# Reading back early-sent rows for expert 0 in place of half of its one-hot products

**Trace summary.** One profiled execution on the slowest core, in us unless ns is written; L12 is line 12 of the kernel. 1 busy time (PEld: TensorE's weight loads), 2 busy tenths in 40 slices (PEclk: granted clock), 3 DMA queues, 4 the chain that ended last, 5 costly groups with the idle time before them and its releaser, 6 DMA issues.

```text
span 453.2 us, 8116 instructions
## 1 busy us (share of the span) xinstructions
PE 431.5 (95%) x3284; PEld 369.5 (82%) x3284; DVE 258.3 (57%) x558; ACT 219.8 (48%) x367; POOL 94.7 (21%) x91
## 2 busy tenths in 40 slices
PE   1999999999999999999999979999999999999993
PEld 1568878877788687899889779898897998998972
DVE  3778984378553878872653732836437146255370
ACT  4777666444354432354643714737337155354470
POOL 1089832132001000052100460030300300201001
PEclk9999999999999999999999989999999999999998
DMA  7875180000000009994999999999897696830000
GB/s 257 266 215 159 18 250 1 0 0 2 1 1 0 2 13 405 390 368 119 345 404 390 409 396 344 407 404 390 320 387 278 235 340 250 309 120 20 1 0 29
DMA packets 46303, 93.41 MB, mean 206 GB/s; under 512 B 3442, under 2 KB 3588, under 8 KB 46261
## 3 DMA queue, kind: packets, MB, share of 16 engines
q1 hardware_dynamic: 42679, 84.49, 51.9%
q0 software_dynamic: 2592, 6.47, 4.4%
q10 hardware_dynamic: 990, 1.84, 1.3%
HBM read 82.57 MB, written 10.99 MB: 206 GB/s over the span
## 4 chain that ended last, share of the span: by engine, by line
PE 94%; DMA 1%; issue 1%; DVE 1%; ACT 1%; POOL 0%; SPq 0%; ACTq 0%; POOLq 0%
PE ps_s L997 35%; PE ps_p L997 32%; PE ps_t L997 23%; PE ps_t L1052 2%; DMA raw<-in_w_tok 1%; PE ps_t L1151 1%; PE ps_p L1206 1%; PE ps_t L1066 1%; DVE wout_lo L743 1%; ACT xt L581 0%; POOL out L563 0%; ACT wtok_hi L588 0%; ACT wout_hi L694 0%; DVE hm_lo L743 0%; DVE xTe L926 0%
## 5 line engine op out<-in xcount | busy, mean ns | idle before, releaser
L997 PE MATMUL ps_s<-xTe,ring 128*128 128x150 f32 x1024 | 136.4, 293 | 3.4 <-issue 2.7
L997 PEld LDWEIGHTS ps_s<-xTe,ring 128*128 128x128 f32 x1024 | 133.4, 191 | 6.0 <-issue 6.0
L743 DVE TENSOR_TENSOR wout_lo<-ring,wout_hi 128x512 fp32r<-128x512 f32 x128 | 84.3, 689 | 24.3 <-ACT wout_hi L694 23.9
L694 ACT ACTIVATE wout_hi<-ring 128x512 fp32r<-128x512 f32 x128 | 78.6, 626 | 9.5 <-PE ps_t L997 3.4
L704 ACT ACTIVATE hmT<-ps_s 128x600 f32<-128x600 f32 x32 | 21.5, 671 | 107.4 <-PE ps_s L997 107.4
L743 DVE TENSOR_TENSOR hm_lo<-hmT,hm_hi 128x512 fp32r<-128x512 f32 x32 | 22.1, 691 | 78.5 <-ACT hm_hi L698 78.5
L997 PE MATMUL ps_t<-wout_hi,hm_hi 128*128 128x512 f32 x128 | 51.7, 404 | 0.5 <-DVE wout_lo L743 0.5
L997 PE MATMUL ps_t<-wout_lo,hm_hi 128*128 128x512 f32 x128 | 50.0, 391 | 0.0
L997 PE MATMUL ps_t<-wout_hi,hm_lo 128*128 128x512 f32 x128 | 49.9, 390 | 0.0
L558 POOL DMA_INDIRECT out<-eorow,to_idx x8 | 8.1, 1015 | 147.3 <-DVE eorow L966 73.9
L997 PEld LDWEIGHTS ps_t<-wout_hi,hm_hi 128*128 128x128 f32 x128 | 24.0, 188 | 8.6 <-DVE wout_lo L743 3.4
(11 more groups left out here) (168 smaller groups left out, 715.9 us busy)
## 6 DMA issues: line engine op xcount, KB each, us to landing
ring<-in_wi SPq DMA_DIRECT2D x32, 1024.0 KB, 14.1
ring<-in_wout SPq DMA_DIRECT2D x32, 1024.0 KB, 14.2
xt<-in_x SPq DMA_DIRECT2D x8, 480.0 KB, 4.3
xs_rows<-vsb SPq DMA_DIRECT2D x8, 301.2 KB, 5.1
raw<-in_w_tok SPq DMA_DIRECT2D x4, 512.0 KB, 7.0
out<-h SPq DMA_DIRECT2D x8, 240.0 KB
h_rows<-h SPq DMA_DIRECT2D x8, 240.0 KB
xrow<-xs_rows ACTq DMA_DIRECT2D x6, 300.0 KB, 7.2
```

The costliest lines, as they stand in the source:

```text
L694: nc.scalar.activation(wouts[0][:, n % WB], ring[s][:, n % 4], ACT.Copy).then_inc(wo_hi, 1)
L743: return nc.vector.tensor_tensor(lo, src, hi.bitcast(F32), ALU.subtract)
L997: return nc.tensor.matmul(o, a, b, start=first, stop=last, **kw)
```

**Starting point.**

- median of three runs: 454.24 us (453.81 to 456.7)
- the profiled execution: 454.98 us, span 453.2 us
- TensorE matmul busy: 431.5 us, 95% of the span
- VectorE, ScalarE, GpSimd busy: 57%, 48%, 21%
- chain that ended last, TensorE's share: 94%
- granted TensorE clock, mean: 0.994
- front ends, expert 0 starts: 202.7 us, 203.3 us

**Task.**

```python
logits = tokens @ gate_weight.T
probs = softmax(logits); top1 = argmax(logits)
mask = one_hot(top1, E)
ranks = cumsum(mask, axis=0) - 1
mask = mask * (ranks < C)                      # C = 150 slots per expert
weight = mask * probs
dispatch = einsum('tec,th->ech', sec_mask, tokens)   # slot c of expert e gets its token
hmid = gelu(einsum('ech,ehi->eci', dispatch, wi))
eout = einsum('eci,eih->ech', hmid, wo)
out  = h + einsum('tec,ech->th', combine_weights, eout)
```

**Change tried.** Sends of tiles 0 to 3 come earlier in the order. GpSimd then waits until all four have landed, loads expert 0's 150 slots from DRAM into `xr0` (in the place of the front's `bcst`), and holds the sends of tiles 4 to 7 until that load has landed. A new TensorE step `early` turns these rows by products with an identity matrix and opens the sum in `ps_s`; the one-hot matrices and products are made for tiles 4 to 7 only and add to it. The sort keys of all steps are drawn up anew; the lines below show those near the change.

```diff
@@ PLAN @@
-    "dispatch": (201.06, 207.82, 208.81, 210.79, 211.78, 213.06, 214.05, 215.04,),
+    "dispatch": (None, None, None, None, 209.13, 210.17, 211.50, 212.77,),
+    "early": (206.98,),
-    "gate": (163.68, 166.50, 172.02, 185.68, 193.23, 200.07, 202.22, 209.80,),
+    "gate": (165.47, 168.00, 174.01, 181.56, 192.93, 198.74, 201.38, 208.14,),
-    "index": (201.70, 209.19, 214.05,),
+    "index": (189.55, 208.35, 213.21,),
-    "pick": (189.28, 204.40, 211.59,),
+    "pick": (183.92, 202.89, 209.81,),
-    "place": (199.11, 208.10, 213.33,),
+    "place": (189.24, 207.26, 211.81,),
-    "project": (123.77, 151.45, 159.35, 167.49, 179.57, 187.16, 194.22, 203.21,),
+    "project": (120.18, 150.65, 158.55, 171.22, 178.77, 186.86, 194.41, 202.37,),
-    "rank": (197.50, 206.64,),
-    "rank_base": (206.00,),
-    "rank_last": (212.77,),
+    "rank": (186.32, 205.80,),
+    "rank_base": (205.16,),
+    "rank_last": (211.21,),
-    "send": (204.66, 206.00, 207.34, 208.68, 211.85, 213.19, 214.53, 216.31,),
+    "send": (191.81, 193.15, 194.49, 195.83, 212.07, 213.41, 214.75, 219.51,),
-    "t_turn": (132.48, 157.52, 166.01, 179.08, 186.67, 197.01, 199.58, 207.33,),
+    "t_turn": (131.68, 156.72, 168.99, 178.28, 185.83, 193.92, 199.73, 206.49,),
-    "v": (52.94, 63.53, 66.32, 98.91, 111.24, 114.47, 120.54, 173.01,),
+    "v": (52.14, 62.73, 65.52, 98.11, 110.44, 113.23, 122.97, 161.34,),
-    "weigh": (203.86, 211.05, 215.51,),
+    "weigh": (191.01, 211.27, 215.37,),
...
+        xr0 = nc.alloc_sbuf_tensor_at("xr0", [CH, 2, C], F32, offset=bcst_at)
...
@@ GpSimd, step "send" @@
                     if i == 0:
                         pool.wait_ge(z_out, Z_COUNT)
+                    if i == HALF:
+                        pool.wait_ge(xr0_in, 16)
                     if i == NT - 1:
                         pool.wait_ge(scat, 16 * i)
                     pool.indirect_dma_start(
                         out=xs_dram, out_offset=bass.IndirectOffsetOnAxis(ap=dst_idx[:, i:i + 1], axis=0),
                         in_=rows[:, i], in_offset=None).then_inc(scat, 16)
+                    if i == HALF - 1:
+
+                        pool.wait_ge(scat, 16 * HALF)
+                        pool.dma_start(xr0[:], xs_row[0, 0]).then_inc(xr0_in, 16)
@@ VectorE, step "place" @@
-                    for t in range(first, end):
+                    for t in range(max(first, HALF), end):
                         at0 = E * (t - first)
                         nc.vector.tensor_scalar(oh0[:, t], cst[0:TT, CO_SLOT:CO_SLOT + CAP], r2[:, at0:at0 + 1],
                                                 r0[:, at0:at0 + 1], ALU.is_equal, ALU.mult).then_inc(oh0_rdy, 1)
@@ TensorE @@
+                elif step == "early":
+
+                    pe.wait_ge(xr0_in, 16)
+                    pe.wait_ge(s_sb, HPB * NT)
+                    for k in range(KC):
+                        for c in range(2):
+                            mm(ps_s[:, k, c * CH:(c + 1) * CH], xr0[:, c, k * P:(k + 1) * P], ident[0:CH, 0:CH], c == 0, False,
+                               skip_group_check=True)
                 elif step == "dispatch":
 
-                    pe.wait_ge(oh0_rdy, i + 1)
+                    pe.wait_ge(oh0_rdy, i - HALF + 1)
                     pe.wait_ge(t_norm, i + 1)
-                    if i == 0:
-                        pe.wait_ge(s_sb, HPB * NT)
                     for k in range(KC):
-                        ins = mm(ps_s[:, k, 0:CAP], rows[:, i, k * P:(k + 1) * P], oh0[:, i], i == 0, i == NT - 1,
+                        ins = mm(ps_s[:, k, 0:CAP], rows[:, i, k * P:(k + 1) * P], oh0[:, i], False, i == NT - 1,
                                  skip_group_check=True)
```

More of the change, by code:

```diff
@@ L57 @@
 PLAN = {
[L58 to L68, removed]
-    "bias": (13.10,),
[L70 to L75, removed]
-    "dispatch": (201.06, 207.82, 208.81, 210.79, 211.78, 213.06, 214.05, 215.04,),
@@ L77 @@
-    "embed": (17.14, 26.93, 33.96, 40.26, 46.56, 57.07, 90.95, 101.70,),
-    "embed_b": (22.69, 30.08, 37.47, 43.77, 49.79, 60.30, 93.76, 106.27,),
-    "gate": (163.68, 166.50, 172.02, 185.68, 193.23, 200.07, 202.22, 209.80,),
[L80 to L89, removed]
-    "index": (201.70, 209.19, 214.05,),
-    "kq": (78.61, 83.77, 88.41, 94.33, 138.40, 143.63, 148.91, 154.19,),
-    "ksum": (75.55, 82.87, 85.53, 93.43, 136.28, 140.75, 146.03, 151.31,),
+    "aT_hi": (47.85, 57.19, 59.96, 62.99, 106.42, 108.96, 119.44, 120.44,),
@@ new lines @@
+    "aT_lo": (49.78, 60.64, 61.36, 66.60, 108.17, 111.96, 120.34, 125.70,),
+    "a_norm": (44.62, 52.53, 56.50, 60.90, 78.45, 105.73, 111.41, 118.75,),
+    "a_rec": (39.29, 51.23, 54.63, 60.22, 71.90, 93.50, 110.73, 118.07,),
+    "a_root": (38.74, 50.25, 53.91, 59.67, 69.86, 91.65, 105.27, 117.52,),
+    "a_stats": (37.32, 48.22, 51.65, 58.27, 67.74, 70.76, 103.87, 116.12,),
+    "a_turn": (45.76, 55.29, 59.06, 62.29, 105.03, 108.26, 117.56, 119.74,),
+    "att_hi": (117.82, 127.56, 155.24, 168.74, 176.80, 184.35, 191.45, 199.21,),
@@ new lines @@
+    "att_lo": (118.72, 128.46, 156.14, 169.64, 177.70, 185.72, 193.39, 200.11,),
+    "attend": (116.02, 125.76, 153.44, 166.46, 175.00, 182.55, 189.65, 197.20,),
+    "bc": (103.69, 164.13,),
+    "bias": (13.10,),
+    "bias_add": (22.94,),
+    "bias_mid": (16.60,),
+    "bias_sum": (19.13,),
+    "den": (96.47, 157.21,),
+    "den_copy": (98.40, 158.81,),
+    "den_inv": (99.71, 159.78,),
+    "dispatch": (None, None, None, None, 209.13, 210.17, 211.50, 212.77,),
+    "early": (206.98,),
+    "embed": (16.34, 24.68, 33.52, 39.46, 46.20, 56.27, 90.15, 100.90,),
@@ new lines @@
+    "embed_b": (21.89, 28.19, 36.67, 42.61, 49.35, 59.50, 92.96, 105.47,),
+    "gate": (165.47, 168.00, 174.01, 181.56, 192.93, 198.74, 201.38, 208.14,),
+    "gate_copy": (169.03, 169.27, 177.35, 183.66, 196.91, 201.25, 202.63, 212.51,),
+    "gate_mean": (55.73,),
+    "gate_mid": (56.84,),
+    "gb": (30.98, 32.07,),
+    "gb_copy": (32.61, 33.42,),
+    "h_affine": (34.37, 42.55, 46.46, 55.25, 60.38, 67.81, 100.92, 113.17,),
+    "h_norm": (29.97, 38.05, 45.31, 53.22, 57.83, 66.86, 99.97, 112.22,),
@@ L93 @@
+    "h_rec": (29.29, 35.59, 44.07, 49.36, 57.13, 66.18, 99.29, 111.54,),
+    "h_root": (27.91, 34.11, 42.85, 48.49, 54.89, 64.65, 98.11, 110.99,),
+    "h_stats": (24.94, 31.24, 39.72, 45.66, 52.79, 62.55, 96.01, 108.89,),
+    "index": (189.55, 208.35, 213.21,),
+    "kq": (77.79, 82.33, 88.25, 93.53, 137.55, 142.83, 148.11, 153.39,),
+    "ksum": (76.17, 79.45, 87.35, 92.63, 135.48, 139.95, 145.23, 150.51,),
     "mask": (
-        113.18, 113.88, 114.58, 115.28, 120.80, 121.50, 122.20, 122.90, 130.40, 131.10, 131.80, 132.50, 157.78,
@@ L95 @@
-        158.95, 159.65, 160.35, 172.47, 173.17, 173.87, 174.57, 179.34, 180.04, 180.74, 181.44, 186.24, 186.94,
-        187.64, 188.58, 194.04, 194.74, 195.44, 196.38,
-    ),
-    "near": (192.46, 205.76, 212.89,),
-    "pick": (189.28, 204.40, 211.59,),
-    "place": (199.11, 208.10, 213.33,),
-    "project": (123.77, 151.45, 159.35, 167.49, 179.57, 187.16, 194.22, 203.21,),
-    "q_div": (106.09, 106.81, 107.53, 108.25, 167.09, 167.81, 168.53, 169.25,),
+        112.68, 113.38, 114.08, 114.78, 121.06, 121.76, 122.46, 123.16, 129.30, 130.00, 130.70, 131.40, 156.98,
@@ L103 @@
+        157.68, 158.38, 159.08, 171.48, 172.18, 172.88, 173.58, 178.54, 179.24, 179.94, 180.64, 186.44, 187.14,
+        187.84, 188.54, 194.11, 194.81, 195.51, 196.21,
+    ),
+    "near": (185.28, 204.25, 212.77,),
+    "pick": (183.92, 202.89, 209.81,),
+    "place": (189.24, 207.26, 211.81,),
+    "project": (120.18, 150.65, 158.55, 171.22, 178.77, 186.86, 194.41, 202.37,),
+    "q_div": (105.29, 106.01, 106.73, 107.45, 165.73, 166.45, 167.59, 168.31,),
     "qk": (
-        69.11, 72.47, 75.11, 77.75, 80.39, 83.03, 85.67, 88.31, 129.84, 132.97, 135.61, 138.25, 140.89, 143.53,
@@ L105 @@
-        146.17, 148.81,
+        68.31, 71.67, 74.31, 76.95, 79.59, 82.23, 84.87, 87.51, 129.04, 132.17, 134.81, 137.45, 140.09, 142.73,
+        145.37, 148.01,
     ),
     "qk_elu": (
-        74.81, 77.63, 79.76, 82.15, 84.79, 87.43, 90.07, 92.71, 135.54, 137.42, 140.01, 142.65, 145.29, 147.93,
-        150.57, 153.21,
+        74.01, 76.81, 78.71, 81.35, 83.99, 86.63, 89.27, 91.91, 134.74, 136.57, 139.21, 141.85, 144.49, 147.13,
+        149.77, 152.41,
     ),
     "qk_exp": (
-        72.01, 75.83, 78.26, 80.65, 83.29, 85.93, 88.57, 91.21, 132.74, 135.92, 138.51, 141.15, 143.79, 146.43,
@@ L113 @@
-        149.07, 151.71,
-    ),
-    "rank": (197.50, 206.64,),
-    "rank_base": (206.00,),
-    "rank_last": (212.77,),
-    "residual": (126.82, 154.50, 164.29, 170.63, 182.62, 190.62, 197.27, 206.26,),
-    "scores": (109.50, 118.80, 128.10, 155.78, 170.28, 177.34, 183.94, 191.49,),
-    "send": (204.66, 206.00, 207.34, 208.68, 211.85, 213.19, 214.53, 216.31,),
-    "tT_copy": (135.28, 164.93, 167.75, 179.83, 187.42, 197.76, 201.32, 208.08,),
```

(60 more changed lines are left out.)

**Estimate beforehand.** The prediction took TensorE to bound the kernel around the change, up to the first expert. From 454.2 us it took off 3.1 us of products and added 2.1 us of waiting: 453.2 us, between 450.6 and 456.6.

**Effect.** Run time went up by 0.73%.

The changed kernel took 460.01 us against 455.15 us (medians of seven runs each). The ratio is 1.0073, 95% interval 1.0044 to 1.0102, or 3.3 us slower; it is not the quotient of the two medians, which lie 4.9 us apart, and the same holds for the ratios of the experiments. The mean granted TensorE clock of the changed kernel's seven runs has a median of 0.981; 60 runs of the kernel before, taken beside the experiments, have 0.992. The profiled execution of the changed kernel was its shortest (456.48 us, span 454.7 us, clock 0.988), so its trace shows the causes but not their full size.

The account below looks back on a forecast made before the run.

Parts of the forecast that it names:

- Four tiles of one-hot products go, 4.2 us, and 1.05 us of products come: TensorE ahead of expert 0: 4.2 us of products removed, eight products turning 75 rows added at 1.05 us, gain about 3.1 us.
- Every product removed is worth its time, since TensorE bounds the stretch: Front up to the first expert: TensorE's products run almost unbroken, so removing them gains their time if the replacing answer has come.
- The new order costs nothing by itself: Front's new order of steps: the sum held no term for it, only 3.1 us gained and 2.1 us added.
- The read-back is about 2 us late: Ahead of the read-back's products: round trip about 9.5 us against 7.4 us left from the fourth send, TensorE waits about 2 us.
- A late read-back costs its wait: TensorE at the read-back's products: lateness adds only the waiting time, 2.1 us in the sum.
- The experts' phase just moves along: From expert 0 on: the phase shifts with the front's end, with no gain or loss of its own.
- The prediction's worst case: Scatter and read-back share full DMA queues and need 13 us, TensorE stands 5.6 us, kernel takes 456.7 us; no separate chance given.

**Why the prediction was wrong.**

The prediction was 453.2 us, between 450.6 and 456.6; the kernel took 460.0 us, outside that range. By the ratio that is 0.73% or 3.3 us more than before (the medians are 4.9 us apart), where a gain of 1 us had been forecast.

**The main cause.** TensorE's granted clock. The change opens pauses of 0.66 and 1.1 us within ten microseconds at the end of the front, and in the profiled execution the clock fell behind each to its lower level, 1.2 GHz, for three to four microseconds. The median of the mean granted clock went from 0.992 to 0.981; 1.1% of 455 us is an estimated 5.0 us, as much as the whole loss. What shows it is that the time falls when work is added. With the read-back's products moved so that nothing waits for the read-back, but with the two pauses still there, the kernel took 1.0058 of the time before at a clock of 0.98. One thrown-away product of 384 columns in the second pause made it 0.9995 (clock 0.990), one in each pause 0.9960 (clock 0.992). The Trainium skill, in "TensorE: Matmul & The Clock Gate", section "What's actually happening", says that the throttled clock is the default and that activity releases it; the trace agrees, with passes 0.43 us apart behind a pause and 0.23 us elsewhere. Not every fall here had a pause ahead of it, though, and not every pause a fall behind it (last section), so the pauses raise how often the clock falls; they do not fix where.

**Step by step.**

- *Four tiles of one-hot products go, 4.2 us, and 1.05 us of products come.* The first is right. The second was sized from transposes of the same shape (0.52 us for eight, doubled); the sixteen passes took 1.75 us at full clock. The gain on TensorE is 2.45 us and not 3.1 us.
- *Every product removed is worth its time, since TensorE bounds the stretch.* This step failed. The one-hot products were also what TensorE did while ScalarE copied a turned tile and VectorE ranked. The removed products and the new ones in the old order, on data that was already there, gave back little: pauses of 0.72 and 0.45 us opened in their place, and from the turning of the fourth tile to expert 0 it took 32.8 us as against 33.6 us: 0.8 us of the 2.45 us.
- *The new order costs nothing by itself.* The prediction had no term for it, and this was the largest omission besides the clock. The new order with all eight tiles' one-hot products took 1.0065 of the time before (3.0 us more), at the clock of before: pauses of 0.73, 0.51, 1.07 and 0.66 us opened. The traces name the copy that TensorE waited for each time, two of VectorE's and two of ScalarE's; that these come late because of the early routing is argued from the order of the steps, not tried by itself.
- *The read-back is about 2 us late.* Of the right kind, and near in size, but in part by luck: 1.1 us in the changed kernel's profiled execution, 2.95 us in that of the kernel with thrown-away products in two places. The first send came 6.1 us after the ranking product and not 5 us. The scatter took 7.5 us from the fourth send and the read-back 3.6 us, a round trip of 11.4 us against the 9.5 us assumed; the queues were not emptier, the DMA share was still 1.00 and 1.02 from 184 to 192 us. But TensorE itself came 4 us late (20.4 us from the ranking product to the read-back's place, not 16.3 us), which hid most of these errors. For the read-back alone the Trainium skill, in "DMA: Bandwidth & Descriptors", section "Anatomy of one DMA — SWDGE (gpsimd) path", has a fixed 2.0 us plus the bytes at 436 GB/s; by that, 300 KB is an estimate of 2.7 us, and the trace has 3.6 us.
- *A late read-back costs its wait.* This is the step that failed most, by a factor of four: the sum had no term for the clock. With 300 KB loaded in good time in the read-back's place the kernel took 0.9973 of the time before; with the real read-back 1.0073. That is 4.5 us for a wait of 1.1 us, and the mean clock differs by 0.010, or 4.5 us. The prediction's worst case, a wait of 5.6 us, gave 456.7 us; the kernel took 460.0 us, and the wait was 1.1 us in the one execution that was traced.
- *The experts' phase just moves along.* This failed too, in the kernel's favour, and nothing in the prediction pointed to it. From the start of expert 0 to the end the profiled executions took 249.9 us before and 246.3 us after the change. A stop of 2.35 us in expert 2 shrank to 0.29 us, and the fall of the clock behind it (1.7 us) went. Without this the loss would have been larger.

**The sum in measured parts.** The new order: +3.0 us (1.0065). The new products in it, with their data there: -4.2 us (0.9973 against 1.0065; the two profiled executions are 4.9 us apart, 2.45 us of products, 1.1 us of a wait for VectorE that made four one-hot matrices less, and 3.1 us in the experts' phase, less 1.7 us of half clock in the front). The real read-back: +4.5 us (1.0073 against 0.9973), nearly all of it clock. Together +3.3 us. Each ratio has an interval of some 0.3 to 0.4% to either side, so a difference of two holds to about 2 us.

**What to carry to other kernels.**

Where the tensor engine never stops, work that looks like pure cost may be what keeps it going; before products are removed, look at which product ends each other engine's latency, and keep a product there. A pause of under a microsecond is to be priced with the clock behind it: here two close ones went with a loss of about 5 us, and a useless product in each took 4.5 us off. When a change comes with a new order of everything, the order is a change of its own and has to be priced, or measured alone.

**What the runs showed of the hardware that was not expected.**

A pause does not fix where the clock falls; it makes falls more frequent. With the new order alone, pauses of 0.51, 1.07 and 0.66 us stood in the front's end, the clock fell behind none of them in the profiled execution, and its median was 0.993. With a pause of 0.66 us and no later one among the front's products, when the rows were there in time, the trace has one fall and the median was 0.991. Where a second pause of 0.66 or 1.1 us followed eight to nine microseconds later, it was 0.981. In two profiled executions, that with both pauses filled and that with a filler ahead of the wait for the read-back, the clock fell behind no pause at all (the kernel's last ten microseconds left aside). What decides it stays open.

In the experts' phase TensorE stops at a fixed place of its program, not of its work. The timelines of the up-projection of expert 2, in the kernel before:

```profile
260.59 2.92 PE L997 MATMUL ps_s<-xTe,ring 128*128 128x150 f32 x21
265.86 7.43 PE L997 MATMUL ps_s<-xTe,ring 128*128 128x150 f32 x43 [2.35 <-issue]
```

after the change, with 8 products fewer (16 passes) ahead of it:

```profile
265.78 5.10 PE L1007 MATMUL ps_s<-xTe,ring 128*128 128x150 f32 x38
271.17 3.59 PE L1007 MATMUL ps_s<-xTe,ring 128*128 128x150 f32 x26 [0.29 <-issue]
```

and with 4 of the 8 put back as filler:

```profile
265.45 4.08 PE L1007 MATMUL ps_s<-xTe,ring 128*128 128x150 f32 x30
270.84 4.51 PE L1007 MATMUL ps_s<-xTe,ring 128*128 128x150 f32 x34 [1.31 <-issue]
```

The stop comes behind 21, 38 and 30 passes: each pass taken out ahead moves it one pass or so on. It lasted 2.35, 2.58 and 2.46 us in the three kernels with as many TensorE products as before, 1.31, 1.01 and 0.76 us with 4, 6 and 7 fewer, and 0.29, 0.42, 0.69 and 0.72 us with 8 fewer. The kernel before has half clock behind the stop besides, and the changed kernel none there:

```profile
264.00:268.00 4.00, 2.14 (x11) 2.14 (x12) 1.49 (x3) 0.00 (x0) 2.96 (x3) 0.81 1.05 406
268.00:272.00 4.00, 4.00 (x26) 4.00 (x26) 1.29 (x2) 1.82 (x3) 3.20 (x3) 0.76 1.04 372
```

From expert 0 to the end the profiled executions took 249.9, 249.4 and 247.6 us with as many products as before, 246.7 to 247.1 us with 4 to 7 fewer, and 246.3 to 246.8 us with 8 fewer. So a shorter program gained up to 3.6 us in a place that the diff does not touch, and this is most of why the old order with the new products took 0.9933. No engine and no semaphore ended the stop; that it is the arrival of instructions behind the weights on the DMA engines is only argued.
